# A layer norm stage written out tile by tile with one tile of lag, and the starts of three stages cut into pieces

## What was changed

Merge has no loop any more: its 64 tiles are written out, and the two pending tiles are transposed only once, after the last. Normalising a tile, and VectorE's small steps for it, come one tile later in the order of their engines; the transposes stay two tiles behind the products. The high parts of the next chunk move from between tiles 0 to 2 of a chunk to tiles 0 and 1 and stand behind the square root. The first product of a chunk waits for its low parts one by one. The end of the attention (last sums, reciprocals, last output piece) is moved behind the first tiles. Expand's first input is loaded while merge ends into a tile that both share, the waits for merge's last stores move to expand's queue, and the identity is no longer loaded again. Expand's and contract's first chunks are quantised in column pieces. The last keys in project are stored in four pieces. Cut to its core:

```diff
-            store_k(NCH - 1, 1, NCH // 2 - 1)
             for s_stored in (*s_qs, *s_ks):
                 sync.wait_ge(s_stored, (NCH // 2) * 16)
             for o, src in enumerate((kT_s, qT_s)):
                 sync.dma_start(raw[:, o:o + 1, :], src[0:P, 0:1, :]).then_inc(s_in, 16)
-            for s_stored in (*s_qs, *s_ks, *s_vs):
+            for g in range(G):
+                sync.wait_ge(s_k, NCH * G + (g + 1))
+                sync.sem_inc(s_mark, 1)
+                sync.dma_start(kT_s[(B - 1) * P:B * P, g:g + 1, CH:S], ko[:, 1, g:g + 1, :]).then_inc(s_ks[1], 16)
+            for s_stored in (*s_qs, s_ks[0], *s_vs):
                 sync.wait_ge(s_stored, (NCH // 2) * 16 + 16)
+            sync.wait_ge(s_ks[1], (NCH // 2) * 16 + G * 16)
...
-        QUARTERS = ((0,), (1, 2), (3,), ())
+        NT, TILES = CPT * CT, NCH * CT
...
+            for c in range(1, NCH):
+                for t in range(CT):
+                    for g in QUARTERS[t]:
+                        low_part(c, g)
+                    add_bias(c, t)
+                if c == 6:
+                    pool.wait_ge(end.s_rb, blocks * 16 + 32)
+                    pool.tensor_tensor(end.oT[:, 1, CH:S], end.pv_out[1][:, :], end.recip[:, :], ALU.mult).then_inc(end.s_out, 1)
...
-            with dve.Fori(0, TURNS) as i:
-                for t in range(NT):
-                    n = i * NT + t
-                    dve.wait_ge(s_xb, n + 1)
-                    dve.wait_ge(s_acc, n + (2 * CT + 1))
-                    dve.scalar_tensor_tensor(xs[:, t, :], acc[:, t % 4, :], factor[:, 0:1], xs[:, t, :], ALU.mult, ALU.add).then_inc(s_sum, 1)
-                    dve.wait_ge(s_sum, n + 5)
-                    dve.bn_stats(stats[:, t, :], xs[:, t, :]).then_inc(s_st, 1)
-                    dve.wait_ge(s_st, n + 1)
-                    dve.sem_inc(s_mark, 1)
-                    dve.bn_aggr(mv[:, t, :], stats[:, t, :]).then_inc(s_var, 1)
-                    if t > 0:
-                        magnitude(i, t - 1)
-                    dve.wait_ge(s_std, n + 1)
-                    dve.reciprocal(rstd[:, t:t + 1], std[:, t:t + 1]).then_inc(s_rstd, 1)
-                    dve.wait_ge(s_rstd, n + 1)
-                    dve.scalar_tensor_tensor(shift[:, t:t + 1], mv[:, t, 0:1], -1.0, rstd[:, t:t + 1], ALU.mult, ALU.mult).then_inc(s_shift, 1)
-                magnitude(i, NT - 1)
-                dve.wait_ge(s_high, i * (NT + 1) + (NT + 1))
-                dve.tensor_reduce(high[:, NT:NT + 1], high[:, :], axis=AX.X, op=ALU.max).then_inc(s_high, 1)
-            dve.wait_ge(s_high, TURNS * (NT + 1) + 1)
-            dve.tensor_copy(xn_max[:, :], high[:, NT:NT + 1]).then_inc(s_high, 1)
+
+            def shifts(n):
+                t = n % NT
+                dve.wait_ge(s_std, n + 1)
+                dve.reciprocal(rstd[:, t:t + 1], std[:, t:t + 1]).then_inc(s_rstd, 1)
+                dve.wait_ge(s_rstd, n + 1)
+                dve.tensor_scalar(shift[:, t:t + 1], mv[:, t, 0:1], rstd[:, t:t + 1], -1.0, ALU.mult, ALU.mult).then_inc(s_shift, 1)
+
+            def magnitude(n):
+                dve.wait_ge(s_xn, NT + n + 1)
+                dve.tensor_reduce(high[:, n:n + 1], xn[:, n % NT, :], axis=AX.X, op=ALU.max, apply_absolute_value=True).then_inc(s_high, 1)
+
+            for n in range(TILES):
+                t = n % NT
+                dve.wait_ge(s_xb, n + 1)
+                dve.wait_ge(s_acc, n + (2 * CT + 1))
+                dve.scalar_tensor_tensor(xs[:, t, :], acc[:, n % 4, :], factor[:, 0:1], xs[:, t, :], ALU.mult, ALU.add).then_inc(s_sum, 1)
+                if n == 1:
+                    dve.wait_ge(end.s_ss, blocks * 16 + 16)
+                    dve.tensor_reduce(end.all_sums[:, :], end.some_sums.rearrange("p o c -> p c o"), axis=AX.X, op=ALU.add).then_inc(end.s_added, 1)
+                    dve.wait_ge(end.s_added, blocks + 1)
+                    dve.reciprocal(end.some_recips[:, :], end.all_sums[:, :]).then_inc(end.s_rec, 1)
+                if n > 0:
+                    shifts(n - 1)
+                dve.wait_ge(s_sum, n + 5)
+                dve.bn_stats(stats[:, t, :], xs[:, t, :]).then_inc(s_st, 1)
+                dve.wait_ge(s_st, n + 1)
+                dve.sem_inc(s_mark, 1)
+                dve.bn_aggr(mv[:, t, :], stats[:, t, :]).then_inc(s_var, 1)
+                if n > 1:
+                    magnitude(n - 2)
+            shifts(TILES - 1)
+            magnitude(TILES - 2)
+            magnitude(TILES - 1)
+            dve.wait_ge(s_high, TILES)
+            dve.tensor_reduce(xn_max[:, :], high[:, :], axis=AX.X, op=ALU.max).then_inc(s_high, 1)
...
-            with act.Fori(0, TURNS) as i:
-                for t in range(NT):
-                    q, g, n = t // CT, t % CT, i * NT + t
-                    for quarter in QUARTERS[g]:
-                        high_part(i * CPT + (q + 1), (q + 1) % 2, quarter, i * (CPT // 2 * 32) + ((q + 1) // 2 * 32 + 32))
-                    act.wait_ge(s_var, n + 1)
-                    act.activation(std[:, t:t + 1], mv[:, t, 1:2], ACT.Sqrt, bias=eps[:, 0:1]).then_inc(s_std, 1)
-                    act.wait_ge(s_shift, n + 1)
-                    act.wait_ge(s_tr, n + 1)
-                    act.activation(xn[:, t, :], xs[:, t, :], ACT.Identity, bias=shift[:, t:t + 1], scale=rstd[:, t:t + 1]).then_inc(s_xn, 1)
-                    if t > 0:
-                        evacuate(i, t - 1)
-                    if g == CT - 1:
-                        act.wait_ge(s_xn, n + (NT + 1))
-                        act.dma_start(x1_s[bass.ds((i * CPT + q) * P, P), :, :], xs[:, q * CT:(q + 1) * CT, :]).then_inc(s_xs[q], 16)
-                evacuate(i, NT - 1)
...
+            def normalised(n):
+                c, t = n // CT, n % NT
+                act.wait_ge(s_shift, n + 1)
+                act.wait_ge(s_tr, n + 1)
+                act.activation(xn[:, t, :], xs[:, t, :], ACT.Identity, bias=shift[:, t:t + 1], scale=rstd[:, t:t + 1]).then_inc(s_xn, 1)
...
+            for n in range(TILES):
+                c, t = n // CT, n % NT
+                act.wait_ge(s_var, n + 1)
+                act.activation(std[:, t:t + 1], mv[:, t, 1:2], ACT.Sqrt, bias=eps[:, 0:1]).then_inc(s_std, 1)
+                if c + 1 < NCH:
+                    for g in QUARTERS[n % CT]:
+                        high_part(c + 1, g)
+                if n > 0:
+                    normalised(n - 1)
+                if n > 1:
+                    evacuate(n - 2)
+            normalised(TILES - 1)
+            evacuate(TILES - 2)
+            evacuate(TILES - 1)
...
-            with pe.Fori(0, TURNS) as i:
-                for t in range(NT):
-                    q, tile = t // CT, t % CT
-                    if tile == 0:
-                        pe.wait_ge(s_lo, (i * CPT + q) * G + 3 * G)
-                    pe.wait_ge(s_sum, i * NT + t + 1)
-                    three_products(pe, acc[:, t % 4, :], lambda part, k: part[:, q % 2, k, tile * P:(tile + 1) * P],
-                                   lambda part, k: part[:, k, :], (hi, lo), (wo_hi, wo_lo)).then_inc(s_acc, 1)
-                    if t > 1:
-                        transposes(i, t - 2)
-                transposes(i, NT - 2)
-                transposes(i, NT - 1)
+            for n in range(TILES):
+                c, t = n // CT, n % CT
+                pe.wait_ge(s_sum, n + 1)
+                three_products(pe, acc[:, n % 4, :], lambda part, k: part[:, c % 2, k, t * P:(t + 1) * P],
+                               lambda part, k: part[:, k, :], (hi, lo), (wo_hi, wo_lo),
+                               lambda k: pe.wait_ge(s_lo, c * G + (2 * G + k + 1)) if t == 0 else None).then_inc(s_acc, 1)
+                if n > 1:
+                    transposes(n - 2)
+            transposes(TILES - 2)
+            transposes(TILES - 1)
...
-            for dst, src in ((ident, ident_in), (bias, b_in)):
-                sync.dma_start(dst[:, :], src).then_inc(s_k0, 16)
+            sync.dma_start(bias[:, :], b_in).then_inc(s_k0, 16)
+            for s_stored in back.s_xts:
+                sync.wait_ge(s_stored, NCH // 2 * 16 + 16)
+            for s_stored in back.s_xs:
+                sync.wait_ge(s_stored, NCH // 4 * 16 + 16)
...
+            dve.wait_ge(s_x[0], 16)
+            for k in range(KD + 1):
+                if k < KD:
+                    x = raw[:, 0, k, :]
+                    dve.tensor_scalar(x, x, scale_x[:, 2:3], 32767.0, ALU.mult, ALU.min).then_inc(s_int, 1)
+                    dve.wait_ge(s_int, k * 3 + 1)
+                    dve.tensor_scalar(x, x, -32768.0, ROUND, ALU.max, ALU.add).then_inc(s_int, 2)
+                if k > 0:
+                    dve.wait_ge(s_hi, k)
+                    dve.scalar_tensor_tensor(lo[:, 0, k - 1, :], raw[:, 0, k - 1, :], ROUND, hi[:, 0, k - 1, :],
+                                             ALU.subtract, ALU.subtract).then_inc(s_lo, 1)
...
+            for k in range(KD):
+                act.wait_ge(s_int, k * 3 + 3)
```

(155 more changed lines are left out.)

74 lines of the change are left out of this document (30 added, 44 removed).

## What the kernel has to compute

```python
x = x + attention(layernorm(x), ctx, ctx)      # 16 heads, causal weighting, output product with Wo, bias bo
x = x + ffn(layernorm(x))

def ffn(x):
    x_sim = quantize_a16(x)                    # one maximum over all of x, then rounding to 16 bits
    hidden = gelu(x_sim @ quantize_w8(W_in) + b_in)
    return quantize_a16(hidden) @ quantize_w8(W_out) + b_out   # again one maximum over all of hidden
```

## Baseline

| what | us |
|---|---|
| median of the timed runs | 3562.25 |
| profiled execution | 3565.28 |
| its span | 3563.3 |
| TensorE busy | 3407.3 (96%) |
| VectorE busy | 2514.6 (71%) |
| ScalarE busy | 2145.6 (60%) |
| GpSimd busy | 1651.1 (46%) |
| TensorE idle before a merge transpose, waiting for a normalised tile | 14.5 in 8 waits |
| transposes of successive tiles in a steady part of merge start at | 2480.62, 2483.64, 2486.67 |
| last store of keys issued in project, first constant of attend issued | 586.48, 592.46 |

### Its profile

How to read it: one execution, slowest core, us unless ns; L and a number is a source line. 1 busy time by engine, 2 the same in 40 slices (tenths; PEclk the granted TensorE clock), 3 DMA queues, 4 the chain that set the end, 5 groups by cost and what they waited for, 6 DMA issues and landing times. The chain is left out here.

```text
span 3563.3 us, 54833 instructions
## 1 busy us (share of the span) xinstructions
PE 3407.3 (96%) x19242; PEld 1385.6 (39%) x19242; DVE 2514.6 (71%) x4052; ACT 2145.6 (60%) x2523; POOL 1651.1 (46%) x808
## 2 busy tenths in 40 slices
PE   6999997999999999999999999979879999799999
PEld 3444443333333333333333333324434444344444
DVE  6777776777777777777777777737754454477775
ACT  3444442577777777777677777655645555566664
POOL 0000001588787887887887887876631111000000
PEclk9999998899999999999999999999989999899999
DMA  5454544232332332322323323128754544566553
GB/s 199 156 179 160 176 154 124 73 90 62 89 89 68 89 83 71 92 74 80 91 66 88 89 62 90 52 90 311 282 202 182 200 188 187 234 244 241 228 212 118
DMA packets 218566, 495.52 MB, mean 139 GB/s; under 512 B 46290, under 2 KB 79954, under 8 KB 191578
## 3 DMA queue, kind: packets, MB, share of 16 engines
q1 hardware_dynamic: 205328, 442.84, 37.2%
q10 hardware_dynamic: 13056, 50.33, 3.7%
HBM read 256.09 MB, written 186.67 MB: 124 GB/s over the span
## 5 line engine op out<-in xcount | busy, mean ns | idle before, releaser
L911 DVE TENSOR_REDUCE p_half_max<-p_scores 128x1 f32<-128x512 f32 x2048 | 1286.6, 684 | 364.5 <-PE p_scores L1037 349.6
L878 POOL TENSOR_TENSOR p_pair_sum<-p_probT 128x1024 f32<-128x1024 f32 x512 | 1205.4, 2362 | 342.9 <-ACT p_probT L1004 342.7
L1004 ACT ACTIVATE p_probT<-p_scoresT 128x1024 f32<-128x1024 f32 x1024 | 1007.2, 1022 | 321.9 <-PE p_scoresT L1059 215.5
L1037 PE MATMUL p_scores<-p_kq 96*128 96x512 f16 x2048 | 699.7, 387 | 10.2 <-DMA p_kq<-p_hi_lo 10.0
L1056 PE MATMUL p_scoresT<-p_kq 106*128 106x512 f16 x2048 | 640.7, 379 | 7.3 <-ACT p_probT L1004 7.2
L1065 PE MATMUL p_acc<-p_probT,p_v 128*32 128x512 f32 x4112 | 506.7, 599 | 0.0
L1037 PEld LDWEIGHTS p_scores<-p_kq 96*128 96x128 f16 x2048 | 190.4, 97 | 583.9 <-DVE p_half_max L911 339.1
L1518 PE MATMUL p_acc<-p_hi,all_win 128*128 128x512 f16 x1024 | 389.9, 381 | 12.5 <-POOL p_lo L1423 12.5
L1518 PE MATMUL p_acc<-p_lo,all_win 128*128 128x512 f16 x1024 | 389.7, 381 | 0.0
L1469 DVE TENSOR_REDUCE p_high<-p_g 128x1 f32<-128x2048 f32 x64 | 146.3, 2286 | 247.1 <-ACT p_g L1500 247.1
L1500 ACT ACTIVATE p_g<-p_acc,p_b_in,p_alpha 128x512 f32<-128x512 f32 x256 | 193.6, 776 | 174.4 <-PE p_acc L1518 174.3
(11 more groups left out here) (193 smaller groups left out, 4305.9 us busy)
## 6 DMA issues: line engine op xcount, KB each, us to landing
h_s<-p_g SPq DMA_DIRECT2D x64, 1024.0 KB, 3.9
p_h<-h_s SPq DMA_DIRECT2D x64, 1024.0 KB, 8.1
p_kq<-p_hi_lo SPq DMA_DIRECT2D x384, 128.0 KB, 2.4
p_x<-x SPq DMA_DIRECT2D x34, 1024.0 KB, 6.6
p_oT<-oT_s SPq DMA_DIRECT2D x36, 512.0 KB, 4.5
p_raw<-xnT_s SPq DMA_DIRECT2D x17, 1024.0 KB, 6.8
end_recip<-recip_s SPq DMA_DIRECT2D x65, 256.0 KB
p_ctx<-ctxT SPq DMA_DIRECT2D x16, 1024.0 KB, 6.9
```

What stands on the lines that cost most here:

```text
L878: pool.tensor_tensor(pair_sum[:, p, j:j + 2, :], probT[:, p % 2, j:j + 2, 0, :], probT[:, p % 2, j:j + 2, 1, :], ALU.add).then_inc(s_pre, 2)
L911: dve.tensor_reduce(half_max[:, par, j * 4 + n // 2, n % 2:n % 2 + 1], scores[:, u % 3, :], axis=AX.X, op=ALU.max, negate=True).then_inc(s ...
L1004: act.activation(probT[:, p % 2, j, :, :], scoresT[:, j % 2, :, :], ACT.Exp).then_inc(s_exp, 1)
L1037: pe.matmul(scores[:, u % 3, :], kq[par][0:QK, 1, j, (blk % 2 * 4 + qt) * P:(blk % 2 * 4 + qt + 1) * P], kq[par][0:QK, 0, j, half * CH:(ha ...
```

## On the chip

Faster: a run takes 1.0% less time than it did.

The kernel after takes 3526.35 us in the median (3525.28 to 3527.11), the kernel before in the same measurement 3563.66. The ratio is 0.9896, with a 95% interval of 0.9882 to 0.991. The time fell by 37.3 us, and the span of the profiled execution by 38.0, from 3563.3 to 3525.3.

A forecast was written before the change was run, and what follows sets the result against it. TensorE was taken to bound the kernel nearly everywhere. Gains of 2 to 3 us in merge, about 13 before expand, 6.5 at contract and 2.5 from key stores summed to about 25, giving 3537 us, range 3513 to 3553.

The forecast's parts named there:

- The lag of one tile: Merge: normalising queued behind the next tile's square root delays the transposes, so a tile takes 3.65 us instead of 3.03.
- the size of the pace: Merge: two tiles take 6.7 or 7.9 us, which makes 3.65 us a tile and 234 us for 64.
- the prediction's terms: Merge, products' end to transpose: 2.13 us to the square root, small steps 0.45, root 0.29, high parts 1.15, normalising 0.8.
- the small steps now inside: Merge: small steps now between a tile's products and its square root add about 0.45 us.
- Merge's first product: Merge's start: it comes 3.4 us earlier because the first product waits for only one low part.
- The gap before expand: Between merge and expand, 22 us before: stores' wait, constant load, whole-chunk rounding, copy and subtraction give way to pieces, about 13 gained.
- Contract's start: Contract starts without the constant and in pieces: about 6.5 us gained.
- the keys stored in pieces: Key stores in pieces give about 2.5 us.
- The rival: Merge: short waits in every tile lower TensorE's clock, costing 30 us and more, kernel 3572 us; chance of slower 0.04.

## Afterwards

### Why the prediction came true in direction and missed in size

The forecast was 3537 us with a range of 3513 to 3553, from a sum of gains of about 25 us; the kernel took 3526.35, 37.3 us less than before.

**The main cause of the gain** is that TensorE no longer stands idle at the edges inside and between stages. The largest piece is the gap between merge and expand, which shrank from 23.3 to 7.5 us, 15.8 of the 38.0 us by which the profiled span fell. With expand's first chunk quantised whole again the gap was 15.3, with merge's last stores waited for in merge again 12.5. So the pieces are worth 7.7 of the gap (5.5 us of kernel time) and the moved wait 5.0 (4.6 us of kernel time); the remaining 3 are the constant load and the first input, now loaded before merge ends, read from the traces alone. The gap before contract shrank from 20.5 to 13.8 us: TensorE's wait before the scale fell from 8.6 to 6.1 and its wait for the first low part from 9.9 to 5.6. Attend's first product comes 3.5 us earlier. These two were not tried by putting the old code back.

**Inside merge** two gains and one loss leave 9.2 us. Putting the drain after every 16th tile back into a written-out merge without the lag (each tile normalised in its own iteration) lengthened merge by 12.7 us and the kernel by 12.0. The merge of the kernel before takes another 16.7 us. In the two traces about 11.5 of these are 11 starts of chunks, which cost 1.05 us each before; about 3.7 are what the loop's three inner ends took beyond the drains that were put back; the rest lies at merge's first and last tiles. Of the chunk starts, the placing of the high and low parts is shown: in the written-out merge without lag, placing them as before made a chunk start cost 0.74 us and took the kernel from 3506.22 to 3512.76 us. The other 0.3 us and the loop's 3.7 were not tried; table loads on ScalarE, 8 in the old merge and 1 in the new, are a candidate. A wait of 7.2 us in the first turn, behind GpSimd waiting 5.43 us for the attention's last reciprocals, is gone, but in the kernel without lag a wait of 6.05 us for an attention output chunk stands in its place: the eighth tile's transposes come 42.5 us after merge's first product in the kernel before, 40.9 in the kernel without lag and 39.0 in the kernel after.

**The lag of one tile works against all this,** as the prediction said. With normalising back in its own tile's iteration, and the high parts ahead of the square root again, the kernel took 3506.22 us, 20.1 less than the kernel after; with lag and order kept and the transposes moved to three tiles behind it took 3502.2. In both, a steady tile takes 3.03 us. So the loss is the distance between normalising and transposes, not the order of ScalarE's queue. Over 62 tiles 0.45 us each would be 28 us (an estimate); merge lost 20.2, since the kernel without lag has the wait of 6.05 us that the slower one escapes. Merge's account is thus about -16.7 for the parts and whatever else went with the loop, -12.7 for the drains, +20.2 for the lag, together -9.2.

**The step that failed** is the size of the pace: "3.65 a tile, 234 us for 64". Measured were 3.48 us a tile, 0.17 less, which is 11 us over 64 tiles and most of the miss: merge and its earlier start gave 12.5 us where 2 to 3 were forecast. The mechanism was the right one, a transpose that waits for a normalising which stands behind the next tile's square root, but the chain was priced too long. In the trace after, 4.13 us pass from the start of VectorE's sum to the transposes in a tile with high parts (2480.53 to 2484.66), where the prediction's terms give 4.53 (2.13 + 0.45 + 0.29 + 1.15 + 0.8, less the 0.29 us between the products' end and the sum), and 3.08 without them (2491.43 to 2494.51), where they give 3.38. Half of the mean difference is the 0.17. Most of it is one term: the small steps now inside, put at about 0.45. From the start of the sum to the square root passed 1.84 us before and pass 2.03 after (2480.53 to 2482.56), so they cost 0.19. The rest is that ScalarE's instructions overlap: the square root is listed with 0.30 us and the high parts start 0.20 after it; these are listed with 1.13, and normalising starts 1.04 after them. The Trainium skill, in "ScalarE: Activation LUTs", section "What ACT_TABLE_LOAD costs", says that back-to-back activations overlap by about 93 ns; the trace agrees with 0.1 us at each link. A chain that repeats 32 times pays for every tenth.

**The other terms** came out near their forecasts. Merge's first product starts 3.3 us earlier relative to attend's end (3.4 forecast). The gap before expand and expand's own waits together give 15.8 - 1.6 = 14.2 (13 forecast). Contract's start gives 6.7 (6.5 forecast) and the keys stored in pieces 3.5 (2.5 forecast), though traces of kernels with the same code there differ by 2.5 us. The 1.1 us in attend was not forecast; it is no more than such traces differ by.

**The rival did not come about.** It had TensorE's clock fall during merge because of the short waits in every tile. In the kernel after, the granted clock was 1.00, the level of 2.4 GHz, from 2430 to 2570 us, though TensorE was busy only 128.44 of these 140 us; in the kernel before it was 0.95 there, since each drain, with idle times of 1.7 and 1.9 us close together, was followed by products 0.43 us apart instead of 0.22, the level of 1.2 GHz.

### What to carry to other kernels

When a step is moved one iteration later in one engine's queue, look whether the consumers of its result have slack for it, and move them by as much if not; otherwise the wait appears on the engine that bounds the kernel. Here that cost 20 us, more than the 12 us of the three drains that writing the loop out removed. To price such a chain, take start-to-start distances from the trace and not the sum of busy times. Where a stage can only start after a maximum over everything, load its first input before that point, quantise it in pieces as large as one step of the consumer, and leave the waits for old stores to the queue that really needs them.

### What was new of the hardware

- VectorE's small shift on 128x1 elements took 158 to 1061 ns (median 376) in the kernel before, as a scalar_tensor_tensor with two inputs in SBUF. Of its 64 instances 20 took 158 to 161 ns; each of the other 44 took 309 ns or more and ends 12 to 19 ns after a GpSimd instruction ends. Written as a tensor_scalar in the kernel after it took 212 to 216 ns every time, though 44 of the 64 start while GpSimd works. From the timeline of the kernel before:

```profile
2618.53 1.15 POOL L1232 TENSOR_TENSOR p_lo<-p_oT,p_hi 128x512 f16<-128x512 f32 x1
2618.68 1.02 DVE L1287 SCALAR_TENSOR_TENSOR p_shift<-p_mv,p_rstd 128x1 f32<-128x1 f32 x1
```

  GpSimd ends at 2619.68 and the shift at 2619.70. The Trainium skill, in "GPSIMD Engine Reference", section "1. Specifications", has GpSimd's SBUF interfaces shared with VectorE, with contention against instructions that have two SBUF inputs; the trace agrees. No run here isolated what it cost the kernel. In steady tiles the shift was off TensorE's path before the change; the one shown stands in a drain, between a square root and the normalised tile for which TensorE waited 1.7 us.
- With TensorE never idle and DMA at 341 GB/s and a share of 0.92 (2430 to 2570 us with the transposes three tiles behind), merge's products started 0.216 us apart in the median, the same as expand's in that kernel at 189 GB/s and a share of 0.48 (2700 to 3000 us): DMA traffic did not slow TensorE.
